# First stage of a token tower: the order of TensorE's work in one iteration

## What was changed

`sum_values` of TensorE now treats batch i-1 in iteration i (it was i-2), and stands between `rank` and `transpose_scan`. ScalarE's `scale_values` is made one iteration earlier to match, with batch 0's ahead of the loop. `count_rest` treats batch i-8 (it was i-7) and stands behind the gate products, ahead of `place`. No product, copy or buffer is added or removed.

```diff
@@ ScalarE
-                if s := it(1):
+                if s := it(0):
                     scale_values(s)
                 if s := it(7):
                     scores(s)
 
+            scale_values(Step(0))
             pipeline(act, LAST, body, first=1)
@@ TensorE
             def body(it):
-                if s := it(2):
-                    sum_values(s)
                 if s := it(4):
                     transpose_x(s)
                 if s := it(6):
@@
                 if s := it(4):
                     gate_products(s)
                 if s := it(8):
+                    count_rest(s)
                     place(s)
                 if s := it(7):
                     rank(s)
+                if s := it(1):
+                    sum_values(s)
                 if s := it(4):
                     transpose_scan(s)
-                if s := it(7):
-                    count_rest(s)
                 if s := it(6):
                     logits(s)
```

## The program it belongs to

```python
g = layer_norm(emb_table[gene], gamma_g, beta_g)
v = layer_norm(w_val[None] * value[..., None] + b_val[None], gamma_v, beta_v)
h = g + v                                             # token rows
x = _layernorm(h)
gates = sigmoid(x @ Wg.T + bg); cands = tanh(x @ Wc.T + bc)
h = h + scan(1 - gates, gates * cands)                # along the 500 tokens
x = _layernorm(h)
scores = sigmoid(x @ gate_w.T); top_scores, top_idx = top_k(scores, 2)
pos = cumsum(one_hot(top_idx)) - 1                    # place of each token in its expert's buffer of 256
```

## Baseline

| | before |
|---|---|
| time, median of 3 | 1685.17 us |
| the profiled execution's own time | 1685.67 us |
| its span | 1683.8 us |
| PE busy in the span | 1378.1 us (82%) |
| DVE busy | 1347.9 us (80%) |
| ACT busy | 1204.6 us (72%) |
| POOL busy | 1073.2 us (64%) |

### Its profile

How to read it: one execution, slowest core, us unless ns; L and a number is a source line. 1 busy time by engine, 2 the same in 40 slices (tenths; PEclk the granted TensorE clock), 3 DMA queues, 4 the chain that set the end, 5 groups by cost and what they waited for, 6 DMA issues and landing times.

```text
span 1683.8 us, 26413 instructions
## 1 busy us (share of the span) xinstructions
PE 1378.1 (82%) x7947; PEld 738.9 (44%) x7947; DVE 1347.9 (80%) x3517; ACT 1204.6 (72%) x2630; POOL 1073.2 (64%) x928
## 2 busy tenths in 40 slices
PE   2577777767669993159999999999999999999996
PEld 2455655555435662024444444444444444444442
DVE  4699989998735553157999999999999999999882
ACT  2799999999523441116787878888887878787876
POOL 6887887783157774874667676767676766664111
PEclk9798899999679997558999999999999999999998
DMA  2122222221147772073656556464647464645430
GB/s 53 41 71 59 61 68 60 59 68 43 45 120 200 189 196 61 21 90 48 80 69 80 69 77 76 70 77 66 85 57 85 59 88 57 75 63 73 58 48 20
DMA packets 175138, 125.72 MB, mean 75 GB/s; under 512 B 53717, under 2 KB 169028, under 8 KB 174996
## 3 DMA queue, kind: packets, MB, share of 16 engines
q1 hardware_dynamic: 140180, 98.67, 35.7%
q0 software_dynamic: 34816, 25.35, 7.7%
HBM read 48.90 MB, written 32.96 MB: 49 GB/s over the span
## 4 chain that ended last, share of the span: by engine, by line
PE 29%; DVE 18%; issue 6%; DMA 3%; POOL 3%; SPq 1%; ACT 0%; POOLq 0%; ACTq 0%
DVE top L1504 11%; PE s_ps L1359 9%; PE max_ps L1346 8%; PE o_ps L1377 8%; DVE h L1522 3%; DMA q_st<-top_rows 3%; PE misc L1335 2%; POOL y_pairs L1189 2%; PE misc L1327 1%; DVE top_parts L1512 1%; DVE o L1551 1%; SPq L1260 1%; DVE c_stats L1530 1%; DVE c_mom L1537 1%; DVE o_inv L1546 1%
## 5 line engine op out<-in xcount | busy, mean ns | idle before, releaser
L1422 ACT ACTIVATE p<-s_ps 125x500 f32<-125x500 f32 x1024 | 553.8, 591 | 162.9 <-PE s_ps L1359 153.8
L1504 DVE TENSOR_REDUCE top<-max_ps 125x2 f32<-125x1000 f32 x512 | 599.7, 1190 | 63.0 <-PE max_ps L1346 57.4
L1346 PE MATMUL max_ps<-k_st,q_st 96*125 96x500 bf16 x1024 | 391.2, 386 | 28.2 <-DVE top L1504 15.1
L1359 PE MATMUL s_ps<-q_st,k_st 98*125 98x500 bf16 x1024 | 403.0, 395 | 10.5 <-DMA q_st<-top_rows 6.9
L1189 POOL DMA_INDIRECT y_pairs<-y_slots,slots_i x256 | 329.1, 1286 | 71.9 <-issue 71.9
L1359 PEld LDWEIGHTS s_ps<-q_st,k_st 98*125 98x125 bf16 x1024 | 138.4, 136 | 295.9 <-ACT p L1422 201.8
L1377 PE MATMUL o_ps<-p,v 125*17 125x500 f32 x2048 | 264.0, 588 | 0.3
L1346 PEld LDWEIGHTS max_ps<-k_st,q_st 96*125 96x125 bf16 x1024 | 141.5, 139 | 101.9 <-DVE top L1504 45.8
L273 POOL DMA_INDIRECT g<-in_L_tok_emb_table,ids_t x116 | 156.6, 1350 | 32.9 <-issue 32.9
L1199 POOL TENSOR_TENSOR c_rstd<-c_var,minus_half 125x4 f32<-125x4 f32 x64 | 66.1, 1033 | 161.8 <-DVE c_var L1541 160.9
L930 POOL DMA_INDIRECT xs<-x_rows,who x128 | 121.2, 947 | 43.6 <-issue 38.1
(11 more groups left out here) (189 smaller groups left out, 2754.0 us busy)
## 6 DMA issues: line engine op xcount, KB each, us to landing
q_st<-q_parts SPq DMA_DIRECT2D x192, 125.0 KB, 5.0
k_st<-k_parts SPq DMA_DIRECT2D x192, 125.0 KB, 7.7
y_slots<-y SPq DMA_DIRECT2D x32, 256.0 KB
x_rows<-x SPq DMA_DIRECT2D x32, 250.0 KB
x_t<-x_t SPq DMA_DIRECT2D x32, 250.0 KB, 3.3
xt<-x_t SPq DMA_DIRECT2D x32, 250.0 KB
out_h<-res SPq DMA_DIRECT2D x32, 250.0 KB
w<-in_L_ffn_w SPq DMA_DIRECT2D x96, 64.0 KB
```

What stands on the lines that cost most here:

```text
L1346: last = pe.matmul(max_ps[:T, t % 2, k, :L], q_st[:NROW, s.q4, head, c * T:(c + 1) * T], k_st[:NROW, s.q4 ^ 1, head, :], start=True, stop= ...
L1359: pe.matmul(s_ps[:T, k, :L], k_st[:, s.q4 ^ 1, head, c * T:(c + 1) * T], q_st[:, s.q4, head, :], start=True, stop=True).then_inc(products, 1)
L1422: act.activation(p[:, t // 4 % 2, t % 4, k, :], s_ps[:T, k, :L], ACT.Exp, scale=float(D) ** -0.5).then_inc(exps, 1)
L1504: dve.tensor_reduce(top[:, t // 8, t // 2 % 4, t % 2 * 2:t % 2 * 2 + 2], max_ps[:T, t % 2, :, :L], axis=AX.X, op=ALU.max, negate=True).the ...
```

## Timing with the edit

The edit saved 0.95% of the run time.

The kernel after takes 1668.29 us (median of 4 runs, 1666.88 to 1669.87), against 1684.2 us for the kernel before (median of 4 as well, 1683.04 to 1685.9): a ratio of 0.9905, 95% interval 0.9888 to 0.9922. The profiled execution of after has a span of 1667.1 us, 16.7 us less than that of before.

A forecast was written before the change was run, and what follows sets the result against it. ScalarE was taken to bound the first stage, with 17.6 us of idle time the most to regain; less 2 us for low-clock effects, 1685 - 15.5 = 1669.5 us, range 1663 to 1680 us.

The forecast's parts named there:

- the engine that bounds: First stage: ScalarE is the tightest engine, 38.10 of 40 us busy, against 36.78 for VectorE.
- the bound on the gain in the steady part: First stage: ScalarE can get back at most its idle time, 4.75% of some 370 us, 17.6 us.
- Its 12 waits ahead of that copy: First stage: ScalarE waits for transposes of normalized rows before copying into xn_t, 19.7 us in 12 of about 27 iterations.
- the hole takes the values' products: First stage: sum_values fits TensorE's wait for the scan, 49.9 us in 30 iterations, 1.7 us each, at high clock only.
- the delay that the prediction feared behind it: First stage: low-clock sum_values delays scan transposes 2 us every second iteration, then VectorE's add, statistics and gates; about 1694 us.
- how much of the bound comes back: First stage: all 17.6 us but 2 us, taken off for late scan transposes and low clock on gate products.
- that taking count_rest off the ring helps: First stage: count_rest moves off the delaying path into a hole ahead of place; no separate size given.

## Afterwards

### Why the prediction was right in its number, and which steps of it missed

Forecast were 1669.5 us with 1663 to 1680 us as the range, and 0.86 for faster. Measured: 1668.29 us, a ratio of 0.9905 [0.9888, 0.9922]. The first stage is told in three parts, by the starts of ScalarE's copy of the transposed rows xn, one for each batch: the ramp (batch 0 to 5), the steady part (batch 5 to 28, 23 iterations) and the end.

**The main cause.** In a steady iteration of the first stage ScalarE is the limit, at 11.87 us. Work of TensorE lies on a ring with it (scan, transposes of the scan, count_rest, logits, values' products, transposes of x, copy, gates, scan) that is short enough at TensorE's high clock and too long at the low one. In the kernel before the granted clock fell to 0.50 for about 6.8 us in 9 of the 23 steady iterations, nearly every third, just over that part of the ring. The values' products took some 3 us instead of 1.8, and the iteration took 13.8 us. The change takes the values' products out of the ring, into the hole ahead of the scan's transposes, and the steady part fell from 290.4 to 278.7 us. TensorE now waits 52.5 us, in 28 iterations, for ScalarE's rows ahead of the transposes of xn, and no longer the other way round. The low stretches also moved with the new order: in the steady part none falls on the values' products any more. How much of the gain is the shorter ring and how much the new place of the low stretches was not separated. Three runs show that the values' products on this path, under the low clock, made the wait: with the values' products moved alone the first stage ended at 458.9 us (472.7 before, 459.6 with the whole change); with half of those products left out and nothing moved the steady part took 274.2 us, and in its one iteration with a 6.8 us low stretch ScalarE waited 0.94 us in place of 1.8; and with nothing moved, but 8 products of zeros an iteration in TensorE's holes, the clock stayed at 1.00, the steady part took 273.1 us and the kernel 0.9877 [0.9861, 0.9894] of before. So the products' place on the path was harmless by itself; place and low clock together made the wait.

**Held: the engine that bounds, and the bound on the gain in the steady part.** The prediction named ScalarE by its 38.10 of 40 us, took its idle time, 17.6 us, as the most to be had, and found nearly all of it ahead of one copy. The steady part of before stood 290.4 - 23 x 11.87 = 17.4 us above its floor, and the runs with filled holes reached that floor. That the two numbers are so close is in part luck: the prediction spread the idle share of one window over some 370 us, the steady part is 290.4 us long, and the stage lasts to 472.7 us. Its 12 waits ahead of that copy fall in 30 iterations between 60 and 430 us, not in about 27. The Trainium skill, Perfetto Trace Analysis, section "Identifying the Most-Contended Engine", says to optimize first the engine with the highest occupancy, and warns that for TensorE the matmul busy share is a poor measure. The trace agrees for ScalarE, if it is read from this stage: 38.10 of 40 us against 36.78 for VectorE, and its 11.87 us are the floor that was reached.

**Held: the hole takes the values' products.** TensorE's wait for the scan ahead of its transposes fell from 49.9 to 6.9 us between 60 and 430 us, and the delay that the prediction feared behind it, VectorE late with its add of the scan, doesn't appear among the waits of that stretch.

**Missed: how much of the bound comes back.** The prediction took 2 us off for the low clock. The steady part got back 11.7 us, so 5.7 us stayed. The clock over the steady part is 0.89 both times: 9 low stretches of about 6.8 us before, 16 after, 14 of them about 3.4 us. After, they fall on the transposes of x and the gate products. The two long ones go with the two iterations of 12.8 us, most others with some 0.1 to 0.5 us each. With the clock at 1.00 and nothing moved no iteration took more than 11.88 us.

**Missed: the ramp.** The prediction had no term for it. There, before `place` and `rank` have any work, ScalarE's iteration is shorter and the gate products are on its path. Low stretches fell on them in three iterations running (waits of 3.50, 2.76 and 2.76 us, where before had 2.03, 1.18 and 1.56 us, in all 4.2 us less), the clock over the ramp was 0.83 against 0.91, and the ramp took 4.4 us longer. This is the low clock over the gate products, which needs no new order: with nothing moved and half of the values' products left out the first gate products ran at the low level too, 1.88 us a pair of instructions in place of 1.00, and the ramp took the same 60.0 us. With the holes filled and nothing moved it took 55.5 us, as before.

**Missed: the end.** The prediction had no term for this either: the last iterations gained 6.2 us. They run about half of the time at the low clock (0.74 before, 0.75 after), and ScalarE is no limit there (49.38 of 74.6 us busy). Its waits for the transposes of x and xn fell there from 15.5 to 8.7 us, those for VectorE stayed. Moving the values' products alone gained 1.8 us there, moving count_rest alone 3.0 us. What the end's clock did to this was not tested.

**Missed: that taking count_rest off the ring helps.** The prediction counted it as a part of the relief, without a price of its own. Alone it makes the kernel slower, 1.0117 [1.0090, 1.0143]: the clock fell to its low level over the ring in every iteration from batch 10 on (mean 0.78 in place of 0.89 over the steady part), and each of these took 13.66 us. That this was the clock, and not the new order, the filler shows: the same order with 8 products of zeros an iteration took 0.9858 [0.9841, 0.9874], and its clock stayed at 1.00 over the steady part. Next to the values' move it did nothing that the runs can tell: the first stage ended at 459.6 us with both and at 458.9 us with the values alone.

The forecast gain was 15.5 us (17.6 less 2) and the measured medians differ by 15.9 us, but by other terms: -11.7 steady, +4.4 ramp, -6.2 end, +0.4 ahead of the ramp make the -13.1 us of the first stage in the profiled runs. The other 3.6 us are in stages that the change doesn't touch, within their spread over the profiled runs (1207.5 to 1211.4 us). The number was right partly because terms that it left out cancelled.

**Still open.** Why the low stretches come every third iteration before, in every one with count_rest moved alone, and irregularly after, was not derived; the runs show where they fell, not the rule. Busy share alone doesn't order the runs: over the steady part the clock was 0.93 with products busy for 186.4 of 274.2 us (half of the values' products left out), 0.89 with 208.6 of 290.4 us (before) and 0.78 with 238.5 of 308.0 us (count_rest moved alone). Nor was it tried how few filler products are enough, or the filler in the kernel after.

### What to carry to other kernels

Before you move work off a path, look at the granted clock in the iterations that wait and in those that don't: in the steady part here only the ones at 0.50 waited. Then the choice is between a shorter path and a busier TensorE, and a few harmless products in its holes brought the first stage down to 451.3 us, the reordering to 459.6 us (ratios of 0.9877 [0.9861, 0.9894] and 0.9905 [0.9888, 0.9922], which just overlap). A reordering also moves the holes and with them the low stretches, so cut the stage into ramp, steady part and end and count iterations, not only totals: a move that looked like pure relief cost 1.2%.

A producer made one iteration earlier needs its buffer free one iteration earlier. With a single PSUM bank the new lag works only behind the point where the reader has emptied it; the same lag at the old place cost 12.8%.

### What the runs showed of the hardware

- TensorE's clock fell to 0.50 in a loop whose longest holes ahead of its products, in the steady part, were about 1.4 and 1.7 us, with products busy for 208.6 of 290.4 us. With the holes partly filled (226.7 of 273.1 us busy) the clock was 1.00 throughout. The Trainium skill, TensorE: Matmul & The Clock Gate, section "What's actually happening", says that the gate is set "based on how busy the PE has been recently", and that there are only two levels. The runs agree that added work kept the clock up, and the durations below come in two sizes; but the run with half of the values' products left out was less busy than the kernel before (186.4 of 274.2 us) and had the higher clock (0.93).
- The same float32 values' products took 0.38 us a pair of instructions at 1.00 and 0.63 us at 0.50; the four logit products, eight instructions, 1.04 and 1.92 us; four transposes of the scan 0.70 and 1.22 us. A ring with such work has two lengths.
- The low stretches can keep step with the loop. With count_rest moved alone the steady iterations from batch 10 on took 13.65 to 13.75 us, with the low stretch at the same place in each, down to the last full one: a pattern that one small move brought on and 8 products of zeros an iteration took away.
- The added products cost nothing that shows: eight 128x512 bfloat16 products took 2.1 us of each iteration in TensorE's holes, and ScalarE's iteration stayed at 11.87 us.
